# A transformer layer in one kernel: the last two top-k choices move into the attention, and the first group takes its context before its tokens

### What is the reference?

```python
# x, ctx: (32, 128, 128); 16 heads of 8
q = split_heads(layernorm(x) @ Wq + bq)
k = split_heads(ctx @ Wk + bk); v = split_heads(ctx @ Wv + bv)
_, idx = top_k(norm(q, axis=-1), 64)            # 64 of 128 tokens per sequence and head
q_s, k_s, v_s = take(q, idx), take(k, idx), take(v, idx)
attn = softmax(q_s @ k_s.T / sqrt(8))
full = zeros; full[idx] = attn @ v_s
x = x + full @ Wo + bo
h = bit_linear(layernorm(x), w1)                # activations to 8 bits, weights to -1, 0, 1
h = silu(depthwise_conv1d(h, conv_w, conv_b))   # 3 taps over the tokens
return x + bit_linear(h, w2)
```

### What was edited?

- The last five rounds of the third choice (set 2) move from stage 1 to `attend(1, 0)` and `attend(2, 1)`. The norms of the fourth set are copied into its mask tile at the end of stage 1, and all its rounds run in `attend(3, 2)` to `attend(5, 4)`. The masks of both sets are turned at steps 3 and 4.
- TensorE waits for the output bias and weights at the first projection and no longer ahead of the attention. On GpSimd the mask rows of set 2 follow the addition of the bias.
- In group 0 the context is turned and projected ahead of the tokens, Wk and Wv are loaded before Wq, and VectorE clears its tiles after the first tokens.
- At the entry of stage 3 the convolutions of the first four sequences are interleaved with the last transposes and projection of the attention. The convolution's banks are renumbered so that the first two are free then.

```diff
-        ybank, obank, xqbank = bank[0:4], bank[6], bank[7]
+
+        ybank, obank, xqbank = bank[2:4] + bank[0:2], bank[6], bank[7]
...
-            for dst, src in ((wq_sb, Wq), (wk_sb, Wk), (wv_sb, Wv)):
+            for dst, src in ((wk_sb, Wk), (wv_sb, Wv), (wq_sb, Wq)):
...
-            mask_rows(NSETS - 2)
             pool.wait_ge(S["bo_in"], 32)
             for g in range(NG):
                 xbo(g)
+            mask_rows(NSETS - 2)
...
+            def stage1(g):
+                if g == 0:
+                    context_turned(0)
+                    act.wait_ge(S["b_in"], 16 * 4)
+                    keys_high(0)
+                    tokens_turned(0)
...
-            context(B - 1)
-            turned(NP - 1)
...
+            act.wait_ge(S["cw_in"], 32)
+            context(B - 1)
             turned_in(0, 0)
+            first_seed(0)
+            first_seed(1)
+            turned(NP - 1)
+            first_seed(2)
+            first_seed(3)
...
+            def keep_norms():
+
+                dve.wait_ge(S["n_ps"], NG)
+                dve.wait_ge(S["nm_ok"], 2)
+                dve.tensor_copy(maskT[:, NSETS - 1, :], psN).then_inc(S["kept_ok"], 1)
+
+            def select_kept():
+                m = NSETS - 1
+                dve.wait_ge(S["negm_ok"], m)
+                dve.wait_ge(S["maskT_ok"], m)
+                dve.wait_ge(S["kept_ok"], 1)
+                dve.tensor_copy(work[:, :], maskT[:, m, :]).then_inc(S["top_step"], 1)
...
+            tokens(0)
+            dve.memset(ones[:, :], 1.0).then_inc(S["const_v"], 1)
+            dve.memset(blocks[:, :, 0:3:2, DK], 1.0).then_inc(S["const_v"], 1)
+            dve.memset(v_all[:, :, VW:2 * VW], 0.0).then_inc(S["const_v"], 1)
+            dve.memset(selw[:, :], 0.0).then_inc(S["const_v"], 1)
...
-                elif g >= 3:
+                elif 3 <= g < NG - 1:
                     m = (g - 3) // 2
                     for i in range(3, ROUNDS):
                         select_round(m, i)
                     select_end(m)
-            select_begin(NSETS - 1)
             split(1)
             values(NG - 1)
+            keep_norms()
...
-            attend(1, 0, {2: lambda: query_masks(0, NSETS - 1), 7: choose(0), 14: choose(1)})
-            attend(2, 1, {2: lambda: weight_magnitudes(), 6: choose(2), 14: choose(3)})
-            attend(3, 2, {6: choose(4), 11: lambda: weight_scales(), 14: choose(5)})
-            attend(4, 3, {6: choose(6), 14: choose(7), 15: lambda: select_end(m)})
-            attend(5, 4, {3: lambda: query_masks(NSETS - 1, NSETS)})
+            m = NSETS - 2
+            attend(1, 0, {2: lambda: query_masks(0, m), 6: choose(m, 3), 10: choose(m, 4), 14: choose(m, 5)})
+            attend(2, 1, {2: choose(m, 6), 6: choose(m, 7), 9: lambda: select_end(m), 12: lambda: weight_magnitudes()})
+            attend(3, 2, {2: lambda: select_kept(), 3: choose(m + 1, 0), 7: choose(m + 1, 1), 11: lambda: weight_scales(),
+                          14: choose(m + 1, 2)})
+            attend(4, 3, {3: choose(m + 1, 3), 7: choose(m + 1, 4), 11: lambda: query_masks(m, m + 1), 13: choose(m + 1, 5)})
+            attend(5, 4, {1: choose(m + 1, 6), 3: choose(m + 1, 7), 5: lambda: select_end(m + 1),
+                          11: lambda: query_masks(m + 1, NSETS)})
...
+            quantise(1, 1)
             residual(NP - 1)
-
-
-            dve.wait_ge(S["x1_ok"], NP)
-            quantise(1, 1)
...
+            def stage1(g):
+                if g == 0:
+
+                    turn_context(0)
+                    keys(0)
+                    products_v(0)
+                    turn_tokens(0)
+                    queries(0)
+                    less_high(0)
+                    return
+                turn_tokens(g)
+                turn_context(g)
+                less_middle(g - 1)
...
-            pe.wait_ge(S["top_step"], SEL * (NSETS - 1) + 1)
             turn_max(1)
...
+                if p == 0:
+                    pe.wait_ge(S["bo_in"], 32)
...
-                        query_masks(0, NSETS - 1)
+                        query_masks(0, NSETS - 2)
                     if t == 2 and n == 10:
                         weight_sums()
-                    if t == 4 and n == 3:
-                        query_masks(NSETS - 1, NSETS)
+                    if t in (3, 4) and n == 10:
+                        query_masks(t - 1, t)
                     if t == NG - 1 and n in (0, 1, 4, 5):
                         weights((0, 1, 4, 5).index(n))
 
-            pe.wait_ge(S["bo_in"], 32)
...
+            def open_bank(b):
+
                 pe.matmul(ybank[b][:, :], ident_b[:, :], w2t[:, :, :].rearrange("p c k -> p (c k)"), start=True, stop=True)\
                     .then_inc(S["flags_ok"], 1)
+
+
+            pe.wait_ge(S["w_sb"], TAPS + 1)
             pe.wait_ge(S["const_t"], 2)
+            open_bank(0)
+            open_bank(1)
+            natural(NP - 1)
             turn_in(0, 0)
-            stage3(0, 0, None, None, True)
+            conv(0, 0, 0)
+            turn_ctx(NP - 1)
+            conv(0, 0, 1)
+            project(NP - 1)
+            open_bank(2)
+            open_bank(3)
+            turn_in(1, 1)
+            conv(0, 0, 2)
+            conv(0, 0, 3)
+            pe.wait_ge(S["x1_ok"], NP)
```

More of the change, by code:

```diff
@@ L169, in xattn_ffn_kernel @@
             stat3 var3 rstd3 f_step xq_ok xqT_ps xqT_sb y_ps z_ok zmax_ok zsc_ok zr_ok zq_ok zt_ps
-            zi_ok o_ps o_ok out_st l_step lsc_ok l_ps l_ok flags_ok seed_ok const_t""".split()
+            zi_ok o_ps o_ok out_st kept_ok l_step lsc_ok l_ps l_ok flags_ok seed_ok const_t""".split()
         S = {n: sem(n) for n in names}
@@ L428, in maxima, with tokens_turned @@
                 act.activation(nmT[p % 2][:, :], nmbank[0:2 * H, 0:2 * T], ACT.Copy).then_inc(S["nm_ok"], 1)
-            def stage1(g):
+            def tokens_turned(g):
                 act.wait_ge(S["xT_ps"], g + 1)
@@ L433, in stage1, with context_turned @@
                 act.activation(xT[:, :], psX[:, :], ACT.Copy).then_inc(S["xT_sb"], 1)
+            def context_turned(g):
                 act.wait_ge(S["cT_ps"], g + 1)
@@ L437, in stage1, with keys_high @@
                 act.activation(cT[:, :], psC[:, :], ACT.Copy).then_inc(S["cT_sb"], 1)
-                if g > 0:
+            def keys_high(g):
+                act.wait_ge(S["k_ps"], g + 1)
+                act.activation(qkp[g][:, 0, 0, :], psK[:, :], ACT.Identity, bias=bk_c[:, 0:1]).then_inc(S["khi_ok"], 1)
+            def stage1(g):
[4 more added lines that the diff above has]
+                    tokens_turned(0)
+                else:
+                    tokens_turned(g)
+                    context_turned(g)
                     low(g - 1)
-                else:
-                    act.wait_ge(S["b_in"], 16 * 4)
                 if g >= 4:
@@ L447, in stage1 @@
                 act.activation(sq[:, :], psQ[:, :], ACT.Square, bias=bq_c[:, 0:1]).then_inc(S["sq_ok"], 1)
-                act.wait_ge(S["k_ps"], g + 1)
-                act.activation(qkp[g][:, 0, 0, :], psK[:, :], ACT.Identity, bias=bk_c[:, 0:1]).then_inc(S["khi_ok"], 1)
+                if g > 0:
+                    keys_high(g)
                 act.wait_ge(S["q_less1"], g + 1)
@@ L587, in stage3, with first_seed @@
                     turned_back(k, 3)
-            for b in range(G):
+            def first_seed(b):
                 act.wait_ge(S["flags_ok"], b + 1)
-                if b == 0:
-                    act.wait_ge(S["cw_in"], 32)
                 seed(0, b)
+            act.wait_ge(S["cw_in"], 32)
+            context(B - 1)
             turned_in(0, 0)
+            first_seed(0)
[3 more added lines that the diff above has]
+            first_seed(3)
             stage3(0, 0, None, None, True)
@@ L605, in _ @@
         def _(dve):
-            dve.memset(ones[:, :], 1.0).then_inc(S["const_v"], 1)
             blocks = v_all[:, :, :].rearrange("p r (z c) -> p r z c", z=3)
-            dve.memset(blocks[:, :, 0:3:2, DK], 1.0).then_inc(S["const_v"], 1)
-            dve.memset(v_all[:, :, VW:2 * VW], 0.0).then_inc(S["const_v"], 1)
-            dve.memset(selw[:, :], 0.0).then_inc(S["const_v"], 1)
             def stats_of(g, step, ok, count):
@@ L692, in _ @@
             moments(0)
+            dve.wait_ge(S["wqk_in"], 16 * 3)
+            for dst, src in ((wkp, wk_sb), (wqp, wq_sb)):
+                for h in range(2):
+                    dve.tensor_copy(dst[:, 64 * h:64 * h + 64].rearrange("p (d k) -> p d k", d=DK),
+                                    src[:, 64 * h:64 * h + 64].rearrange("p (k d) -> p d k", d=DK)).then_inc(S["wp_ok"], 1)
+            tokens(0)
[3 more added lines that the diff above has]
+            dve.memset(selw[:, :], 0.0).then_inc(S["const_v"], 1)
             dve.wait_ge(S["const_v"], 4)
@@ L696, in _ @@
                               ident[:, :].rearrange("p (h d k) -> p h k d", h=2, d=DK), AX.X, ALU.add).then_inc(S["selw_ok"], 1)
[L697 to L702, removed]
```

(40 more changed lines are left out.)

### What does the profiler show before the change?

How to read it: one execution, slowest core, us unless ns; L and a number is a source line. 1 busy time by engine, 2 the same in 40 slices (tenths; PEclk the granted TensorE clock), 3 DMA queues, 4 the chain that set the end, 5 groups by cost and what they waited for, 6 DMA issues and landing times.

```text
span 326.6 us, 8297 instructions
## 1 busy us (share of the span) xinstructions
PE 279.7 (86%) x3002; PEld 163.8 (50%) x3002; DVE 252.1 (77%) x822; ACT 217.8 (67%) x407; POOL 83.6 (26%) x132
## 2 busy tenths in 40 slices
PE   0999878592188899899999999869999999999993
PEld 0656545351145566565656666534455555554552
DVE  7358749767088999999999896856789889887466
ACT  1588854452075778787888778754769687687674
POOL 7576855432190000598000001110101101010000
PEclk9999997978587999999999999979999999999998
DMA  5359999999404436000000000000001101101102
GB/s 167 114 162 272 286 280 301 282 300 300 154 4 98 102 83 155 4 6 7 8 5 6 4 4 5 3 0 0 2 0 33 34 0 32 32 1 33 32 2 64
DMA packets 25275, 27.57 MB, mean 84 GB/s; under 512 B 2566, under 2 KB 23430, under 8 KB 23686
## 3 DMA queue, kind: packets, MB, share of 16 engines
q1 hardware_dynamic: 24438, 26.95, 29.7%
q0 software_dynamic: 512, 0.13, 0.2%
q10 hardware_dynamic: 288, 0.00, 0.0%
HBM read 18.16 MB, written 8.39 MB: 81 GB/s over the span
## 4 chain that ended last, share of the span: by engine, by line
PE 55%; DVE 25%; issue 5%; SPq 5%; DMA 5%; ACT 4%; POOL 0%; DVEq 0%
PE bank L1268 25%; DVE negmax L676 11%; PE bank L1041 6%; PE bank L1148 6%; PE bank L1005 5%; DMA op_most<-op_most 3%; SPq L258 3%; PE bank L1278 2%; DVE ctxn L754 2%; DVE work L638 2%; DMA bo_r<-in_L_xattn_bo_dram 2%; PE bank L1288 2%; PE bank L1177 2%; DVE top L636 1%; PE bank L1135 1%
## 5 line engine op out<-in xcount | busy, mean ns | idle before, releaser
L676 DVE TENSOR_REDUCE negmax<-bank 128x4 f32<-128x512 f32 x128 | 83.1, 683 | 24.0 <-PE bank L1041 24.0
L468 ACT ACTIVATE probs<-bank 128x512 f32<-128x512 f32 x128 | 74.1, 596 | 35.6 <-PE bank L1135 35.0
L1268 PE MATMUL bank<-w1t,xqT 128*128 128x512 f32 x192 | 88.2, 599 | 0.7 <-ACT xqT L510 0.7
L1041 PE MATMUL bank<-op_most 64*128 64x128 bf16 x448 | 41.8, 225 | 13.5 <-DMA bo_r<-in_L_xattn_bo_dram 8.9
L1268 PEld LDWEIGHTS bank<-w1t,xqT 128*128 128x128 f32 x192 | 34.3, 190 | 33.6 <-issue 32.5
L356 POOL TENSOR_TENSOR rstd<-vare,minus_half 128x4 f32<-128x4 f32 x16 | 16.8, 1048 | 129.0 <-DVE vare L619 128.8
L1148 PE MATMUL bank<-probs,v_all 128*18 128x128 f32 x1024 | 44.6, 282 | 2.4 <-ACT probs L468 1.1
L1135 PE MATMUL bank<-op_most 64*128 64x128 bf16 x448 | 42.9, 224 | 0.0
L1041 PEld LDWEIGHTS bank<-op_most 64*128 64x128 bf16 x448 | 25.2, 97 | 32.7 <-DVE negmax L676 12.7
L338 POOL MEMSET op_most<- 128x512 f32 x56 | 26.5, 526 | 11.9 <-DVE xn L623 11.9
L827 DVE TENSOR_REDUCE zmax<-z 128x1 f32<-128x512 f32 x32 | 21.7, 679 | 9.8 <-ACT z L515 9.6
(11 more groups left out here) (136 smaller groups left out, 454.0 us busy)
## 6 DMA issues: line engine op xcount, KB each, us to landing
op_most<-scr SPq DMA_DIRECT2D x42, 256.0 KB, 9.1
scr<-qkp SPq DMA_DIRECT2D x6, 768.0 KB, 9.0
ctx_sb<-in_ctx_dram SPq DMA_DIRECT2D x8, 256.0 KB, 5.7
out_dram<-osb SPq DMA_DIRECT2D x7, 256.0 KB, 2.3
x_all<-in_x_dram SPq DMA_DIRECT2D x3, 512.0 KB, 7.0
scr<-op_most SPq DMA_DIRECT2D x2, 768.0 KB, 10.8
op_last<-scr SPq DMA_DIRECT2D x6, 256.0 KB, 4.7
x_all<-in_x_dram SPq DMA_DIRECT2D x2, 256.0 KB, 3.2
```

The lines of the kernel that those rows point to most:

```text
L468: act.activation(probs[N % PRING][:, :], tbank[n % TRING][:, :], ACT.Exp, scale=SCALE).then_inc(S["exp_ok"], 1)
L676: dve.tensor_reduce(negmax[N // 8 % 2][:, b % 2, h0:h0 + 7:2], sbank[N % SRING][:, :].rearrange("p (h k) -> p h k", h=4), AX.X, ALU.max, n ...
L1041: yield pe.matmul(sbank[N % SRING][:, i * T:(i + 1) * T], qop[s][rows, k, c], kop[s][rows, k, c], start=True, stop=True)
L1268: last = pe.matmul(ybank[b][:, :], xqT[u][:, b, tap:tap + T], w1t[:, tap, :], start=False, stop=(tap == TAPS - 1), skip_group_check=True)
```

### How fast was the old version?

| | before |
|---|---|
| median time of 3 runs | 328.4 us (326.37 to 329.56) |
| profiled execution, time | 328.44 us |
| profiled execution, span | 326.6 us |
| granted TensorE clock, mean of the span | 0.956 |
| TensorE, VectorE, ScalarE, GpSimd busy | 279.7, 252.1, 217.8, 83.6 us |

### What was expected?

It took two TensorE waits to bound the attention's start and a nearly always busy VectorE the attention; -12 - 0.5 + 4 + 1 - 3 - 1 = -11.5 us, from 328.4 to 317 us, range 311 to 323 us.

### Faster or slower?

New time over old: 0.9861, so faster.

| | before | after |
|---|---|---|
| median time, 20 runs each | 328.66 us | 324.78 us |
| lowest, highest | 326.23, 331.31 us | 321.06, 327.12 us |
| profiled execution: span | 326.6 us | 322.8 us |
| granted TensorE clock, mean | 0.956 | 0.954 |

The ratio is 0.9861, 95% interval 0.983 to 0.9892: the change makes the kernel 1.4% faster, about 4.6 us. The forecast was 317 us.

What follows compares the result with a forecast made beforehand.

Steps and rivals of the forecast that it cites:

- TensorE's two known waits: Before the attention: for VectorE's last five rounds and norms copy, 74.61 to 78.68 us, then 8.86 us for the output bias.
- Start of the attention: With both TensorE waits removed, the attention starts near 76.5 us and not at 88.6 us: 12 us less.
- low clock: Around the stall before the attention, part of the low granted TensorE clock of 0.68 goes: 0.5 us less.
- the moved maxima: Group 0's second-half maxima, needed within some 7 us, must land on DMA queues still full: +1 us, an estimate.
- The forecast's way to no gain at all: Attention: late mask rows for groups 6 and 7, bubbles every round, maxima's move takes over the 9 us stall; 329 us.
- The rounds out of stage 1: Five rounds of the third choice, about 4.1 us on VectorE, leave stage 1, counted within the 12 us earlier start.
- The rounds in the attention: The five rounds run where VectorE is busy 36.12 of 38 us; nearly all returns, plus extra copies: +4 us.
- Entry of the feed-forward part: After the attention's last transposes, the first convolution starts about 4.5 us earlier, ScalarE gives part back: 3 us less.
- First group: At the start, 1.98 us of clearing leaves VectorE's way to the first tokens; DMA binds soon after: 1 us less.

### Why was the prediction wrong?

The direction was right and the size wrong: 317 us forecast, 324.78 us measured, -11.5 us against about -4.6 us (-3.8 us between the two profiled executions).

The main cause: the attention could not start when TensorE's two known waits were gone, because two transfers on the full DMA engines were the next gates. Its first buffers share memory with the split queries and keys of the last group, group 7, and ScalarE and VectorE wait until the store of those parts has landed. The store is issued at 75.88 us and landed 8.3 us later; the first exponential ran at 84.35 us. The row maxima that TensorE needs for the transposed scores landed at about 81.9 us. With both gates open (buffers laid out apart and the two moves issued earlier) the attention started at 78.2 us, 1.2 us after the last maxima of stage 1 and not 8.4 us, and the kernel took 316.5 us, ratio 0.963 to the kernel before, against 0.986 with the change as it stands. With the store's gate alone open the start came 5.7 us after these maxima, with the moves alone earlier 8.6 us, and the ratios stayed at 0.985 and 0.987.

Point by point:

- **Start of the attention, forecast -12 us and -0.5 us of low clock, +1 us for the moved maxima.** This step failed. It measured -5.0 us. It took the wait that ended last, for the bias, as the only one, and didn't ask what else would have ended soon before it. Before the change the store was issued at 75.68 us and landed 9.0 us later, at 84.7 us, hidden behind the bias that came at 88.6 us. Between its landing and the first exponential, which ran at 89.4 us, lie 4.7 us: about what the change gained. The moved maxima were seen as a risk of 1 us on the second half of group 0; they held TensorE 5.84 us on the first, until 81.92 us. The forecast's way to no gain at all had them take over the stall; but the store, which the forecast names nowhere, ended 2.4 us later and held the start. No low clock was given back, as 6 us of idle TensorE remained: granted clock 0.70 from 73 to 90 us, before 0.68.
- **The rounds out of stage 1.** The forecast counted their 4.1 us as part of an earlier start. They brought none: with only the bias wait moved and all rounds left in stage 1 the attention started at 81.2 us, and with the choices put back into the changed kernel at 83.2 us, both no later than the 84.35 us of the change. They overlapped a transfer that had to be waited for anyway: in both kernels the store was still the last gate. This holds only as long as it is. With the rounds in stage 1 ScalarE turns to the last maxima 4.1 us after the store's issue, without them at about that issue; in the kernel with both gates open, where the attention follows these maxima by 1.2 us, the rounds would thus hold it back by an estimated 4 us. No kernel with both gates open and the rounds in stage 1 was run.
- **The rounds in the attention, forecast +4 us.** Right in kind and near in size: VectorE gained 3.2 us of work in the first five steps, and these took 2.6 us longer, 3.3 us against the kernel with the choices put back. In a stretch at the full clock it was 47.1 us in all five kernels with the choices moved and 44.4 us in all three without, so 2.7 us of it is the choices'.
- **Entry of the feed-forward part, forecast -3 us.** Right in kind; measured -2.1 us. The first convolution came 5.2 us closer to the last transposes, but ScalarE's activations stood behind its seeds and the table load.
- **First group, forecast -1 us.** Nothing seen: the last store of stage 1 goes out at 75.88 us, before at 75.68 us. The cleared 1.98 us only moved from the first group's path to the second's, and from 57 to 76 us the DMA engines are full (busy share 1.06). The kernels' stores at this point differ by up to 2 us, so 1 us would not have shown.

With the wait for the bias put back into the changed kernel it took 329.7 us, 0.5% more than before (ratio 1.000 to 1.010): the whole measured gain hangs on that one wait, and as the kernel stands the move of the choices is a loss that the feed-forward entry nearly pays for. A kernel with the bias wait moved and nothing else took 320.3 us, ratio 0.974 (0.963 to 0.985), where the full change has 0.986 (0.983 to 0.989); the two intervals just overlap, so that the full change is the worse of the two is likely but not shown.

The Trainium skill, page "DMA: Bandwidth & Descriptors", section "Queues, rings and completion order", says that each DMA engine takes the descriptors of one queue in ring order. The trace agrees: the 16 KB of maxima, ready at 64.8 us, were issued on SyncE's queue at 73.14 us behind six product loads of 256 KB and landed at 81.9 us, 8.8 us later and within 0.4 us of the last of these loads, which took 9.7 us. By the same section, queues of SyncE and ScalarE are different rings on the same 16 engines; no run here tells whether the other queue itself helped.

What stays open is why the store's landing differs so much, read in one execution of each kernel. It took 9.0 us before the change, 8.3 us after, 7.9 and 8.1 us with the bias wait back and with the moves alone earlier, 6.7 and 6.3 us with the buffers apart, and 4.9 and 5.7 us in the two kernels with the choices in stage 1. In those last two the weight loads are issued only after the store has landed, at 81.9 us or later, while in the changed kernel they go out from 77.57 us, beside the store. That would be a further price of moving the choices, but the kernel before, with its loads at 81.4 us, has the longest landing of all, so it isn't shown.

### What carries over to other kernels?

When a wait is to be removed, list every other condition of the instructions behind it and when each would have been met without it; the gain ends at the second latest. Conditions that come from shared memory belong on the list: a buffer of the next phase that lies over a tile still being stored waits for the landing and not for the issue. Work on an engine that idles beside such a transfer is free, and moving it into a stretch that the engine bounds turns it into cost, here 2.7 us. Once the transfer is out of the way the same work is the next gate, so the order in which gates are opened decides what each is worth.

### What did the runs show of the hardware?

- A store of 768 KB on DMA engines that were all busy when it was issued took between 4.9 and 9.0 us from issue to landing in eight kernels, one execution each, whose traffic up to its issue was nearly the same. A start that hangs on such a landing moves with it: 81.2 us in the kernel with the bias wait alone moved, 84.35 us in the changed kernel.
- In the changed kernel TensorE computed nothing from 76.1 to 81.9 us. Its granted clock was down to half (1.2 GHz, 0.50 from 79 to 88 us) and stayed there to 88.5 us, 4 us into the attention. In the kernel with both gates open, where TensorE was busy 4.86 of 6 us from 76 to 82 us, the clock was at full speed from 66 us on; its first five steps took 77.4 us, with the choices in them, against 79.8 us.
